# Edge terms of a sum of four Relus: edge columns as hinges on VectorE, edge rows on GpSimd

### Which function is being tuned?

```python
def _L2_conv_ref(x, gk1, gk2, w1, b1, gamma1, beta1, w2, b2, gamma2, beta2):
    out = jnp.zeros_like(x)
    for e in range(E):                       # E = 4
        g = _gate(x, gk1[e], gk2[e])         # x * m: only the first four rows of each image stay
        y = _conv(g, w1[e], stride=1, pad=1) + b1[e][None, :, None, None]
        y = jax.nn.relu(_bn(y, gamma1[e], beta1[e]))
        y = _conv(y, w2[e], stride=1, pad=1) + b2[e][None, :, None, None]
        y = _bn(y, gamma2[e], beta2[e])
        y = jax.nn.relu(y + x)
        out = out + y
    return out
...
x = x + _L2_conv_ref(_gn(x), ...)
x = x + _L3_conv_ref(_gn(x), ...)
```

### What was edited?

The edge rows become rows 0 to 6 and 63. ScalarE writes a copy of U's last row ahead of its first, and the last row of Z ahead of the others, so that one instruction handles the eight rows. VectorE shifts them (Z times scale, plus U), and GpSimd does the rest: for each expert the larger of that and the negative offset, the sum of the four, and the addition to X. It uses max(u, -z) + z = Relu(u + z); a maximum with a sum behind it is called a hinge here. The edge columns (rows 7 to 62) are added straight into X on VectorE: for each expert and side one hinge, and one subtraction of the summed negative offsets for each side. Rows 59 to 62 are added to X in the same way by four hinges and one subtraction. Seven bands, rows 7 to 58, still pass the three engines: VectorE takes the Relu of two images of the first band, ScalarE all others. The expert copies of the first band are made ahead of the batch norm's averages. The statistics are taken by band, in nine pieces.

```diff
-RELU_ROWS = ((8, 16), (16, 24), (24, 32), (32, 40), (40, 48), (48, 56), (56, H - 1), (6, 8))
+RELU_ROWS = tuple((7 + CR * i, 7 + CR * (i + 1)) for i in range(6)) + ((55, 59),)
 N_RELU = len(RELU_ROWS)
-Z_ORDER = (2, 3, 0, 1)
-COPY_BANKS = (4, 5, 6, 7, 0, 1) * 6
+HINGE_ROWS = (59, H - 1)
+COPY_BANKS = (4, 5, 6, 0, 7, 1) * 5
...
-            step(gp.tensor_tensor(Q2[:, 5, :], RSQ[:, 1:1 + NE], PAR[:, G2:G2 + NE], ALU.mult))
+            gp.tensor_tensor(Q2[:, 5, :], RSQ[:, 1:1 + NE], PAR[:, G2:G2 + NE], ALU.mult).then_inc(scale_ready, 1)
+            gp.wait_ge(scale_ready, 1)
             gp.wait_ge(mean_ready, 1)
-            step(gp.tensor_tensor(Q2[:, 6, :], N4[:, 2, :], Q2[:, 5, :], ALU.mult))
-            gp.tensor_tensor(Q2[:, 6, :], Q2[:, 6, :], PAR[:, BE2:BE2 + NE], ALU.add).then_inc(bn2_ready, 1)
-            gp.wait_ge(norm2_done, 1)
-            edge = lambda m: m[:, 6 * W:(H - 1) * W].rearrange("p (r c) -> p r c", c=W)[:, :, 0:W:W - 1]
-
-            sides = Z[:, :, 6 * W:7 * W:W - 1]
-            step(gp.tensor_tensor(ZC[:, :, :], sides, Q2[:, 5, :].rearrange("p (e a) -> p e a", a=1).broadcast_to([P, NE, 2]), ALU.mult))
-            step(gp.tensor_tensor(ZC[:, :, :], ZC[:, :, :], Q2[:, 6, :].rearrange("p (e a) -> p e a", a=1).broadcast_to([P, NE, 2]), ALU.add))
-            gp.tensor_tensor(EC[:, :, :, :], edge(U).rearrange("p (a r) c -> p a r c", a=1).broadcast_to([P, NE, H - 7, 2]),
-                             ZC[:, :, :].rearrange("p e (a c) -> p e a c", a=1).broadcast_to([P, NE, H - 7, 2]), ALU.add).then_inc(edge_cols_step, 1)
-            gp.wait_ge(edge_cols_step, 1)
-            gp.tensor_scalar(EC[:, :, :, :], EC[:, :, :, :], 0.0, None, ALU.max).then_inc(edge_cols_step, 1)
-            gp.wait_ge(edge_cols_step, 2)
-            gp.tensor_tensor(EC[:, 0:2, :, :], EC[:, 0:2, :, :], EC[:, 2:4, :, :], ALU.add).then_inc(edge_cols_step, 1)
-            gp.wait_ge(edge_cols_step, 3)
-            gp.tensor_tensor(EC[:, 0, :, :], EC[:, 0, :, :], EC[:, 1, :, :], ALU.add).then_inc(edge_cols_step, 1)
-            gp.wait_ge(edge_cols_step, 4)
-            gp.tensor_tensor(edge(X), edge(X), EC[:, 0, :, :], ALU.add).then_inc(edge_cols_added, 1)
-            gp.wait_ge(edge_rows_relu, 2)
-            gp.tensor_tensor(T2[2][:, 0:7 * W], T2[2][:, 0:7 * W], T2[3][:, 0:7 * W], ALU.add).then_inc(edge_sum_step, 1)
-            gp.wait_ge(edge_rows_relu, 4)
-            gp.tensor_tensor(T2[0][:, 0:7 * W], T2[0][:, 0:7 * W], T2[1][:, 0:7 * W], ALU.add).then_inc(edge_sum_step, 1)
-            gp.wait_ge(edge_sum_step, 2)
-            gp.tensor_tensor(T2[0][:, 0:7 * W], T2[0][:, 0:7 * W], T2[2][:, 0:7 * W], ALU.add).then_inc(edge_sum_step, 1)
-            gp.wait_ge(edge_sum_step, 3)
-            gp.tensor_tensor(X[:, 0:6 * W], X[:, 0:6 * W], T2[0][:, 0:6 * W], ALU.add).then_inc(edge_rows_added, 1)
-            gp.tensor_tensor(X[:, (H - 1) * W:PIX], X[:, (H - 1) * W:PIX], T2[0][:, 6 * W:7 * W], ALU.add).then_inc(edge_rows_added, 1)
+            by_column = lambda m: m.rearrange("p (e a) -> p e a", a=1).broadcast_to([P, NE, 4])
+            offsets = NZ[:, :, 4]
+            step(gp.tensor_tensor(offsets, N4[:, 2, :], Q2[:, 5, :], ALU.mult))
+            gp.tensor_tensor(offsets, offsets, PAR[:, BE2:BE2 + NE], ALU.subtract).then_inc(offsets_ready, 1)
+            gp.wait_ge(offsets_ready, 1)
+            gp.wait_ge(raw_z_copied, 2 * NE)
+            step(gp.tensor_tensor(NZ[:, :, 0:4], Z[:, :, 7 * W:8 * W:21], by_column(Q2[:, 5, :]), ALU.mult))
+            step(gp.tensor_tensor(NZ[:, :, 0:4], by_column(offsets), NZ[:, :, 0:4], ALU.subtract))
+            step(gp.tensor_tensor(NZS[:, :, :], NZ[:, 0:2, :], NZ[:, 2:4, :], ALU.add))
+            gp.tensor_tensor(NZS[:, 0, :], NZS[:, 0, :], NZS[:, 1, :], ALU.add).then_inc(offsets_ready, 1)
+            gp.wait_ge(offsets_ready, 2)
+
+            half = OT[0]
+            gp.wait_ge(edge_rows_shifted, 1)
+            gp.tensor_scalar(half[:, :], T2[0][:, :], NZ[:, 0, 4:5], NZS[:, 0, 4:5], ALU.max, ALU.subtract).then_inc(edge_sum_step, 1)
+            for e in range(1, NE):
+                gp.wait_ge(edge_rows_shifted, e + 1)
+                gp.tensor_scalar(T2[e][:, :], T2[e][:, :], NZ[:, e, 4:5], None, ALU.max).then_inc(edge_sum_step, 1)
+                gp.wait_ge(edge_sum_step, 2 * e)
+                gp.tensor_tensor(half[:, :], half[:, :], T2[e][:, :], ALU.add).then_inc(edge_sum_step, 1)
+                gp.wait_ge(edge_sum_step, 2 * e + 1)
+            gp.tensor_tensor(X[:, 0:7 * W], X[:, 0:7 * W], half[:, W:CH], ALU.add).then_inc(edge_rows_added, 1)
+            gp.tensor_tensor(X[:, (H - 1) * W:PIX], X[:, (H - 1) * W:PIX], half[:, 0:W], ALU.add).then_inc(edge_rows_added, 1)
...
+            act.activation(UB[:, 0:W], X[:, PIX - W:PIX], ACT.Identity, bias=NMR[:, 0:1], scale=RS[:, 0:1]).then_inc(norm2_done, 1)
...
-                act.activation(Z[:, e, :], ps[e][:, :], ACT.Copy).then_inc(raw_z_copied, 1)
+                act.activation(Z[:, e, W:CH], ps[e][:, 0:7 * W], ACT.Copy).then_inc(raw_z_copied, 1)
+                act.activation(Z[:, e, 0:W], ps[e][:, 7 * W:CH], ACT.Copy).then_inc(raw_z_copied, 1)
             act.wait_ge(z_by_expert, 1)
             for i in range(N_RELU):
                 _, m = relu_px(i)
                 if i >= 2:
                     act.wait_ge(experts_summed, i - 1)
-                for b in range(1, B):
+                for b in range(2 if i == 0 else 0, B):
                     act.wait_ge(experts_copied, B * i + b + 1)
                     act.activation(RE[i % 2][:, b, 0:m], copy_bank(i, b)[:, 0:m], ACT.Relu, bias=ZE[:, 0:1]).then_inc(relu_by_scalar, 1)
-                if 1 <= i < 1 + NE:
-                    e = Z_ORDER[i - 1]
-                    act.wait_ge(edge_rows_step, i)
-                    act.activation(T2[e][:, 0:7 * W], T2[e][:, 0:7 * W], ACT.Relu, bias=Q2[:, 6, e:e + 1]).then_inc(edge_rows_relu, 1)
...
+            pe.wait_ge(norm2_done, 2)
+            copy_experts(0, 0, 3)
+            fill(1)
+            pe.wait_ge(raw_z_copied, 2)
+            copy_experts(0, 3, 4)
+            pe.wait_ge(raw_z_copied, 4)
...
+            pe.wait_ge(averages_copied, 1)
+            copy_experts(1, 0, 1)
             pe.wait_ge(averages_copied, 2)
-
-            def copy_experts(i):
-
-                a, m = relu_px(i)
-                for b in range(B):
-                    uses = [n for n in range(4 * i + b) if COPY_BANKS[n] == COPY_BANKS[4 * i + b]]
-                    use = uses[-1] if uses else -1
-                    if use >= 0 and use % B == 0:
-                        pe.wait_ge(relu_by_vector, use // B + 1)
-                    elif use >= 0:
-                        pe.wait_ge(relu_by_scalar, use // B * (B - 1) + use % B)
-                    p = slice(32 * b, 32 * b + 32)
-                    pe.matmul(copy_bank(i, b)[:, 0:m], REPL[p, :, :], U[p, a:a + m], start=True, stop=True).then_inc(experts_copied, 1)
-
-            copy_experts(0)
+            copy_experts(1, 1, 2)
+            copy_experts(1, 2, 4)
+            pe.wait_ge(raw_z_copied, 2 * NE)
 
             for i in range(N_RELU):
-                if i + 1 < N_RELU:
+                if 1 <= i < N_RELU - 1:
                     copy_experts(i + 1)
                 _, m = relu_px(i)
-                pe.wait_ge(relu_by_vector, i + 1)
-                pe.wait_ge(relu_by_scalar, (B - 1) * (i + 1))
+                if i == 0:
+                    pe.wait_ge(relu_by_vector, 2)
+                pe.wait_ge(relu_by_scalar, 2 + B * i)
                 if i >= 2:
...
-            def relu_share(i):
-
-                _, m = relu_px(i)
-                ve.wait_ge(experts_copied, B * i + 1)
-                if i >= 2:
-                    ve.wait_ge(experts_summed, i - 1)
-                ve.tensor_scalar(RE[i % 2][:, 0, 0:m], copy_bank(i, 0)[:, 0:m], ZE[:, 0:1], 0.0, ALU.add, ALU.max).then_inc(relu_by_vector, 1)
-
-            def stats3(k):
-
-                return ve.bn_stats(ST[:, k, :], X[:, k * CH:(k + 1) * CH])
-
-            def edge_rows(i):
-
-                e = Z_ORDER[i]
-                ve.scalar_tensor_tensor(T2[e][:, 0:6 * W], Z[:, e, 0:6 * W], Q2[:, 5, e:e + 1], U[:, 0:6 * W], ALU.mult, ALU.add)
-                ve.scalar_tensor_tensor(T2[e][:, 6 * W:7 * W], Z[:, e, 7 * W:8 * W], Q2[:, 5, e:e + 1], U[:, (H - 1) * W:PIX], ALU.mult, ALU.add).then_inc(edge_rows_step, 1)
-
-            relu_share(0)
-            ve.wait_ge(bn_input_ready, 4)
             step(ve.tensor_tensor(N4[:, 1, :], N4[:, 0, :], QS[:, 0:NE], ALU.add))
-            ve.tensor_tensor(N4[:, 2, :], PAR[:, B2:B2 + NE], N4[:, 1, :], ALU.subtract).then_inc(mean_ready, 1)
-            for i in range(N_RELU):
+            ve.tensor_tensor(N4[:, 2, :], N4[:, 1, :], PAR[:, B2:B2 + NE], ALU.subtract).then_inc(mean_ready, 1)
+            for b in range(2):
+                ve.wait_ge(experts_copied, b + 1)
```

(135 more changed lines are left out.)

### What did one profiled run look like?

The page is one execution under the profiler, slowest core; times in us unless marked ns, Lnnn a source line. Parts: engine busy times, 40 slices in busy tenths (PEclk is TensorE's granted clock), DMA queues, the critical chain, the costliest instruction groups (busy, mean ns, idle before and its releaser), DMA issues.

```text
span 360.1 us, 13103 instructions
## 1 busy us (share of the span) xinstructions
PE 343.1 (95%) x5868; PEld 280.8 (78%) x5868; DVE 245.0 (68%) x375; ACT 96.0 (27%) x213; POOL 131.2 (36%) x277
## 2 busy tenths in 40 slices
PE   4999999999999999999999999799999999799993
PEld 3668999999999999999999999533376632467672
DVE  4684878888879789888888798833434269902262
ACT  1462002504225025034231050100051269432200
POOL 3538766849888250060151000318001065200001
PEclk9999999999999999999999999999999999999999
DMA  7913000000201203003013733242000000031023
GB/s 239 232 36 97 6 3 2 3 4 24 68 2 33 61 2 75 18 12 80 2 40 85 163 71 82 67 106 66 2 2 0 4 4 0 2 85 42 4 90 149
DMA packets 11688, 18.55 MB, mean 51 GB/s; under 512 B 3760, under 2 KB 4272, under 8 KB 11504
## 3 DMA queue, kind: packets, MB, share of 16 engines
q1 hardware_dynamic: 11056, 16.66, 18.3%
q10 hardware_dynamic: 576, 1.05, 0.8%
HBM read 6.13 MB, written 2.10 MB: 23 GB/s over the span
## 4 chain that ended last, share of the span: by engine, by line
PE 86%; DVE 8%; DMA 2%; issue 1%; POOL 1%; ACT 0%; POOLq 0%; SPq 0%; DVEq 0%; ACTq 0%
PE ps L894 55%; PE ps L1001 8%; PE ps L1101 5%; PE ps L1126 5%; PE ps L1042 3%; PE ps L1072 2%; DMA X<-in_x 2%; PE ps L948 2%; PE ps L1085 1%; PE ps L1032 1%; PE ps L966 1%; DVE UB L1155 1%; DVE ST L1389 1%; DVE PROD L1189 1%; PE ps L960 1%
## 5 line engine op out<-in xcount | busy, mean ns | idle before, releaser
L894 PE MATMUL ps<-WHI,HI 32*128 32x512 f32 x1152 | 147.6, 386 | 0.5 <-DVE PQ L1159 0.5
L894 PE MATMUL ps<-WHI,LO 32*128 32x512 f32 x1152 | 147.5, 386 | 0.0
L894 PE MATMUL ps<-WLO,HI 32*128 32x512 f32 x1152 | 146.8, 385 | 0.0
L894 PEld LDWEIGHTS ps<-WHI,HI 32*128 32x128 f32 x1152 | 131.4, 183 | 1.2 <-DVE PQ L1159 0.6
L894 PEld LDWEIGHTS ps<-WHI,LO 32*128 32x128 f32 x1152 | 130.9, 183 | 1.5 <-issue 1.0
L894 PEld LDWEIGHTS ps<-WLO,HI 32*128 32x128 f32 x1152 | 131.3, 183 | 0.6
L1189 DVE TENSOR_TENSOR PROD<-ps,PT 128x512 f32<-128x512 f32 x128 | 85.2, 684 | 28.1 <-PE ps L894 28.1
L1197 DVE TENSOR_REDUCE RED<-PROD 128x64 f32<-128x1024 f32 x64 | 78.1, 1220 | 2.2
L548 POOL TENSOR_TENSOR LO<-UB,HI 128x630 fp32r<-128x630 f32 (+1 forms) x24 | 34.8, 1481 | 62.8 <-ACT HI L752 54.7
L788 ACT ACTIVATE SUMS<-TURN 32x128 f32<-32x128 f32 x112 | 34.5, 308 | 52.9 <-DVE TURN L1205 51.7
L752 ACT ACTIVATE HI<-UB 128x630 fp32r<-128x630 f32 (+1 forms) x24 | 15.8, 722 | 92.5 <-PE ps L894 83.9
(11 more groups left out here) (258 smaller groups left out, 314.8 us busy)
## 6 DMA issues: line engine op xcount, KB each, us to landing
SK<-X SPq DMA_DIRECT2D x104, 64.0 KB, 2.0
RA<-in_w SPq DMA_DIRECT2D x12, 192.0 KB, 5.3
out_x<-OT SPq DMA_DIRECT2D x8, 256.0 KB, 2.2
SK<-X SPq DMA_DIRECT2D x4, 384.0 KB, 5.2
YQ<-IMG SPq DMA_DIRECT2D x16, 66.0 KB, 2.3
X<-in_x ACTq DMA_DIRECT2D x4, 256.0 KB, 5.9
X<-in_x SPq DMA_DIRECT2D x4, 256.0 KB, 5.5
W2A<-in_w2a SPq DMA_DIRECT2D x4, 144.0 KB, 2.5
```

Source lines behind the costliest of these rows:

```text
L894: ins = pe.matmul(product_bank(n), strip_pixels(m, b, g, tap), wt[32 * b:32 * b + 32, tap, :], start=(i == 0), stop=(i == PROD_TAPS - 1))
```

### What were the times without the change?

| what | value |
|---|---|
| median of 3 runs | 362.4 us (362.31 to 362.76) |
| the profiled execution: time / span | 361.93 us / 360.1 us |
| busy share of the span | PE 95%, DVE 68%, POOL 36%, ACT 27% |
| mean granted TensorE clock | 0.998 |
| the stage of the four Relus, span time | first expert copy at 290.34 us, last statistics end at 311.57 us |
| start of the fourth layer's first convolution | 314.64 us |

### What happened to the run time?

Change in run time: +1.9%.

The changed kernel took 369.24 us (median of 4 runs, 367.51 to 370.56) against 362.36 us before: the ratio is 1.019, 95% interval 1.0167 to 1.0213, so 6.9 us slower. The profiled execution took 370.56 us, its span is 367.5 us (360.1 before).

What follows compares the result with a forecast made beforehand. VectorE was taken to bound the kernel: 16.5 us of work after 292.7 would end near 309.4, but some 10 us of waits for GpSimd move the end to about 319.6, 8 us later; forecast 370 us, range 361 to 374.

Steps and rivals of the forecast that it cites:

- VectorE bounds the stage, and what moves its end moves the whole time: Changed stage: VectorE runs nearly gap-free to 311.57 us; the next norm and convolution wait for its last statistics.
- GpSimd and VectorE take turns: Edge work: a two-SBUF-source VectorE operation takes 0.62 us alone, 1.30 on meeting a GpSimd addition, ending 0.41 after it.
- Each of nine VectorE operations waits for a GpSimd operation, some 10 us: Last shift and eight column hinges overlap GpSimd's nine edge-row operations (11.5 us); each waits, some 10 us together.
- A loss of clock was left to the top of the range: TensorE might lose clock while stalled behind VectorE; unpriced, allowed for only by the range's top, 374 us.
- With nothing held up, VectorE ends 2.2 us earlier and the kernel takes 360.2 us: Rival: columns hardly meet GpSimd, VectorE goes through its stage in 16.5 us, ending near 309.4; chance of faster 0.20.

### Why the prediction gave the right time from the wrong shares

The main cause of the slowdown is TensorE's clock, the second is the turns between VectorE and GpSimd. With nine fillers (matmuls whose result nothing reads) put back into TensorE's waits, the changed kernel took 364.49 us instead of 369.24: 4.75 us less. The kernel before took 362.36 us beside the changed kernel and 361.82 beside the one with fillers, so the slowdown itself fell from 6.9 to 2.7 us, by 4.2. With GpSimd's two-tensor additions made one-tensor operations as well (the edge rows' sum left out), it took 362.02 us, the time of the kernel before (ratio 0.9999, 0.9987 to 1.0011): another 2.5 us, of which the traces show 1.2 as turns.

- **VectorE bounds the stage, and what moves its end moves the whole time.** Right for most of it: its last statistics ended 5.5 us later, and 0.5 us of that was there before the stage began. Nearly all of the rest of the 7.4 us between the two spans, 1.8 us, came behind VectorE: nine fillers mostly at half clock took 5.67 us where they take 4.15 at full clock, and held up the next convolution.
- **GpSimd and VectorE take turns.** The mechanism was right for GpSimd's additions. A subtraction on 56 elements took 0.28 us when no addition ran and 1.22 beside a GpSimd addition, 0.08 us past its end. The Trainium skill, page "SBUF — State Buffer", section "SBUF: two separate sides", says that GpSimd and a VectorE operation with two SBUF inputs share one pair of ports by an exclusive lock for a whole instruction. The trace agrees for GpSimd's two-tensor additions. For its one-tensor operations it does not: four column hinges, which have two SBUF inputs, took 1.58 us in all, mostly beside a maximum of 1.73 us, which reads SBUF too.
- **Each of nine VectorE operations waits for a GpSimd operation, some 10 us.** This step failed. It counted the four maxima, which take 2.08 us once and some 1.6 three times, as waits of their whole length; they slowed at most one VectorE operation each, near their start, by some 0.2 to 0.4 us. Against the additions one column hinge, one subtraction and two row hinges lost some 0.8 to 1.1 us each: 3.7 us in the changed kernel. With the nine fillers in place VectorE comes at other moments, and only one subtraction and one row hinge meet an addition, at some 1 us each.
- **A loss of clock was left to the top of the range.** This step failed too: the clock was given no term in the sum, and it cost most. It was meant for a stall of TensorE behind VectorE. The later falls, at 309 and 316 us, followed one (TensorE had waited 2.31 and 1.88 us for a row addition). The first came before GpSimd's first edge-row operation at 295.52 us: of eight fillers behind the expert convolution the change left one, and the later expert copies are spread in ones and twos, so that TensorE had 26 matmul records from 288 to 292 us where the kernel before has 37, and the clock was at 0.50 from some 292 to 299 us. The first expert sum took 1.94 instead of 1.07 us, the copies ahead of it 2.73 instead of 1.25, and VectorE stood idle 2.07 us. The Trainium skill, page "TensorE: Matmul & The Clock Gate", section "Part 1: The HAM clock gate", says that the array runs at 1.2 GHz unless recent activity releases it to 2.4. The trace agrees on the two levels: its windows read 0.50 and 1.00, and those between can be read as windows with both.
- **With nothing held up, VectorE ends 2.2 us earlier and the kernel takes 360.2 us.** This failed too. With both causes taken away the last statistics ended 25.9 us behind the expert convolution, against 26.1 before. The columns with their two subtractions took 3.8 us where 2.2 were counted (a column hinge takes 0.35 us, not 0.28, the subtractions were left out of that sum, and GpSimd's one-tensor operations still delay some), and the hinge rows 2.9 where 2.3 were counted.

So 370 us was close to 369.24 by luck: a term of 10 us for the turns, too large by 6 us or more, stood in for a clock that cost 4.2 to 4.75 us and for a gain of 2.2 us that is not there.

How far the two causes can be added is only partly settled. Either one alone, taken away, brought the time to 365.5 us (eight fillers at the start, or one-tensor additions), 3.7 us less each and together more than the 6.9 us. The traces show one thing that both gains share, the second fall of the clock: from 306 to 312 us it read 0.77 in the changed kernel, 1.00 with the eight fillers and 0.99 with the one-tensor additions. That a late TensorE also shifts which hinges meet an addition was read from the traces, not tested by itself. So the shares depend on the order: with the clock mended first it is 4.75 and 2.5 us, with the additions first 3.7 for them and 3.5 for the fillers. One open end is left: with five fillers and one-tensor additions one execution took 361.93 us and four others 363.46 to 364.83, and only the fast one was traced; with four fillers more all ten lay between 361.62 and 362.59.

### What carries over to other kernels?

A filler matmul is part of the schedule: whoever takes the copies or sums of a stage apart should look at the granted clock by windows, ahead of every TensorE step that others wait for, before looking for contention. Fillers belong where TensorE waits in any case; five of them in a wait that had gone held up ScalarE by 2.25 us. When VectorE and GpSimd both work on SBUF, count GpSimd's two-tensor operations as walls of their own length, and its one-tensor operations as a small delay near their start (0.2 to 0.4 us here).

### What did the runs show of the hardware that was not expected?

- GpSimd's kind of operation decides: made one-tensor at about the same length (1.50 to 1.62 us instead of 1.27), its additions no longer held VectorE until their end; the longest row hinge fell from 1544 to 785 ns.
- A VectorE operation with a single SBUF tensor waits too: the subtraction of 56 elements (TENSOR_SCALAR, SBUF to SBUF) took 1.22 us beside an addition on GpSimd.
- Expert copies and small matmuls did not hold the clock. After the fourth copy of the first band, which ended at 288.95 us, TensorE ran the averages and two copies (four matmul records) until 292 us, and the clock fell to 0.50; with four fillers more in that time, and one ahead of it, it stayed at 1.00.
